# Scaling before the running maximum on VectorE, and the first down product of block 0 placed inside tile 32

**Profiler page.** One profiled execution on the slowest core, in us unless ns is written; L12 is line 12 of the kernel. 1 busy time (PEld: TensorE's weight loads), 2 busy tenths in 40 slices (PEclk: granted clock), 3 DMA queues, 4 the chain that ended last, 5 costly groups with the idle time before them and its releaser, 6 DMA issues.

```text
span 750.8 us, 14329 instructions
## 1 busy us (share of the span) xinstructions
PE 734.1 (98%) x5480; PEld 536.2 (71%) x5480; DVE 561.5 (75%) x1126; ACT 348.4 (46%) x677; POOL 99.4 (13%) x137
## 2 busy tenths in 40 slices
PE   5999999999999999999999999999999999999998
PEld 4544444444577887888768887788878887688864
DVE  5467777887789776888768885898758886577757
ACT  4788856434254542455325543255424442143424
POOL 1211377783323000000000000000000000000000
PEclk9999999999999999999999999999999999999999
DMA  8887584656646545343543335343443333453202
GB/s 311 282 282 229 179 273 141 226 171 219 208 134 172 167 155 161 114 145 99 182 134 117 127 127 172 108 155 122 141 162 102 99 100 118 128 172 104 99 29 84
DMA packets 44788, 117.33 MB, mean 156 GB/s; under 512 B 5424, under 2 KB 5680, under 8 KB 43568
## 3 DMA queue, kind: packets, MB, share of 16 engines
q1 hardware_dynamic: 44720, 116.42, 47.8%
HBM read 99.62 MB, written 16.78 MB: 155 GB/s over the span
## 4 chain that ended last, share of the span: by engine, by line
PE 76%; DVE 12%; issue 5%; ACT 4%; DMA 1%; SPq 0%; DVEq 0%; POOL 0%; ACTq 0%
PE ps_v L582 13%; PE ps_v L584 13%; PE ps_v L583 13%; PE ps_y L709 12%; PE ps_g L584 5%; PE ps_g L582 5%; PE ps_g L583 5%; DVE h L1149 2%; DVE h_max L1162 2%; ACT g L818 2%; DVE h L1227 2%; DVE xs L1058 1%; PE ps_v L775 1%; DMA q<-in_up_t_dram 1%; PE ps_v L600 1%
## 5 line engine op out<-in xcount | busy, mean ns | idle before, releaser
L582 PE MATMUL ps_v<-x_hi,w_hi 128*128 128x256 f16 x968 | 264.2, 273 | 4.4 <-DVE ps_v L1137 1.5
L583 PE MATMUL ps_v<-x_lo,w_hi 128*128 128x256 f16 x968 | 264.1, 273 | 0.0
L584 PE MATMUL ps_v<-x_hi,w_lo 128*128 128x256 f16 x968 | 264.1, 273 | 0.0
L800 ACT COPY ps_g<-ps_v 128x256 f32<-128x256 f32 x96 | 34.3, 357 | 214.4 <-PE ps_v L584 214.4
L811 ACT ACTIVATE g<-ps_g,w_unscale 128x512 f32<-128x512 f32 x128 | 87.3, 682 | 66.9 <-PE ps_g L584 66.8
L1162 DVE TENSOR_TENSOR h_max<-g,h_max 128x512 f32<-128x512 f32 x120 | 85.6, 713 | 35.5 <-ACT g L818 28.2
L818 ACT ACTIVATE g<-h 128x512 f32<-128x512 f32 x128 | 81.3, 635 | 62.2 <-DVE h L1149 61.4
L1137 DVE TENSOR_TENSOR ps_v<-ps_v,p 128x256 f32<-128x256 f32 x96 | 41.3, 431 | 90.9 <-PE ps_v L584 90.8
L582 PEld LDWEIGHTS ps_v<-x_hi,w_hi 128*128 128x128 f16 x968 | 94.8, 98 | 20.3 <-DVE ps_g L1132 2.7
L584 PE MATMUL ps_g<-x_hi,w_lo 128*128 128x256 f16 x392 | 107.4, 274 | 0.0
L582 PE MATMUL ps_g<-x_hi,w_hi 128*128 128x256 f16 x392 | 107.3, 274 | 0.0
(11 more groups left out here) (139 smaller groups left out, 925.3 us busy)
## 6 DMA issues: line engine op xcount, KB each, us to landing
w_lo<-w_lo_dram SPq DMA_DIRECT2D x96, 448.0 KB, 3.3
q<-in_up_t_dram SPq DMA_DIRECT2D x16, 512.0 KB, 4.9
xt<-in_x_cols_dram SPq DMA_DIRECT2D x8, 1024.0 KB, 5.2
res<-in_x_rows_dram SPq DMA_DIRECT2D x26, 256.0 KB, 3.6
out_dram<-res SPq DMA_DIRECT2D x26, 256.0 KB, 2.7
sums<-in_up_t_dram SPq DMA_DIRECT2D x12, 512.0 KB, 4.6
xs<-in_x_rows_dram SPq DMA_DIRECT2D x22, 256.0 KB, 3.7
w_lo_dram<-w_lo SPq DMA_DIRECT2D x16, 256.0 KB, 4.3
```

Of the source, the lines that this page charges most:

```text
L582: pe.matmul(to, w_hi[:, wh:wh + P], hi, start=start and kt == 0, stop=False, skip_group_check=True)
L583: pe.matmul(to, w_hi[:, wh:wh + P], lo, start=False, stop=False, skip_group_check=True)
L584: last = pe.matmul(to, w_lo[:, wl:wl + P], hi, start=False, stop=(kt == 1), skip_group_check=True)
```

**Old kernel.**

- median of three runs: 751.35 us (749.39 to 752.73)
- profiled execution, its own time: 752.66 us
- its span in the profile: 750.8 us
- TensorE (PE) matmul busy: 734.1 us, 98% of the span, 5480 instructions
- VectorE (DVE) busy: 561.5 us, 75%
- ScalarE (ACT) busy: 348.4 us, 46%
- GpSimd (POOL) busy: 99.4 us, 13%
- chain that ended last: PE 76%, DVE 12%, issue 5%, ACT 4%
- granted TensorE clock, 80 to 735 us: 1.00 in every stretch

**Computes.**

```
scale = cond @ norm_w.T + 1.0
ms = jnp.mean(x * x, axis=-1, keepdims=True)
h = x * (scale[:, None, :] * jax.lax.rsqrt(ms + EPS))
u = h @ up_w.T
val, gate = jnp.split(u, 2, axis=-1)
h = val * jax.nn.gelu(gate, approximate=False)
# act_quant: per row, scale = 127 / max|h|, round(h * scale)
# weight_quant: mean|w|, round to -1, 0, 1
hq = h + jax.lax.stop_gradient(act_quant(h) - h)
wq = down_w + jax.lax.stop_gradient(weight_quant(down_w) - down_w)
y = hq @ wq.T
return y + x
```

**Patch.** On TensorE, `down(0, 0)` is taken from the end of tile 31 and put into tile 32, between `first_pair(32)` and `second(32)`. On VectorE, the calls of `scaled` for the preceding block go from behind `peak_of` and `residual` to ahead of them, behind `second_val`; `rounded` stays where it was. Nothing else is touched: the same instructions run, in another order on two engines.

```diff
@@ TensorE, main loop
                 if seven_before:
                     third(n - 1)
                     gates(n - 1)
+
+                if n == 2 * J:
+                    down(b - 2, 0)
                 if seven:
                     second(n)
@@
-                if b >= 1 and j == J - 1:
+                if b >= 1 and j == J - 1 and n + 1 != 2 * J:
                     down(b - 1, 0)
@@ VectorE, main loop
                 if 1 <= n < NJ + 1 and in_seven(n - 1):
                     second_val(n - 1)
-                if n >= 2:
-                    peak_of(n - 2)
-                if b >= 2 and j < 4 and n < NJ:
-                    residual(b - 2, j, ps_y[:, j % 2, :])
+
                 k = j - Q_FIRST
                 tiles = []
                 if 1 <= b < NB and 0 <= k < len(Q_COUNT):
                     tiles = Q_ORDER[sum(Q_COUNT[:k]):sum(Q_COUNT[:k + 1])]
                 for t in tiles:
                     scaled(b - 1, t)
+                if n >= 2:
+                    peak_of(n - 2)
+                if b >= 2 and j < 4 and n < NJ:
+                    residual(b - 2, j, ps_y[:, j % 2, :])
                 if n < NJ and in_seven(n):
                     seed_gate(n)
```

**After the run.** Change in run time: -0.47%.

The changed kernel took 747.12 us, the median of six runs (746.48 to 748.39); the kernel before took 750.94 us in the same comparison (749.39 to 752.73). The ratio is 0.9953, with a 95% interval of 0.9937 to 0.9969. On 750.94 us that is 3.8 us less, between 2.3 and 4.7 us.

The account below looks back on a forecast made before the run. TensorE was taken to bound the kernel, so only its few gaps could shrink. The down quarter's 0.9 us and the scaling's 2.8 us sum to 3.7, of which 3.6 was kept: 751.35 - 3.6, about 747.8 us, range 746.2 to 749.8.

Parts of the forecast that it names:

- the term for VectorE: Moved scaling: where TensorE waits for VectorE, at most 4.5 us, of which 60 to 65% goes, 2.8 us.
- 0.9 us was forecast: Tile 32: ScalarE's copies run under the moved down product, so the 1.01 us gap between starts loses about 0.9 us.
- The estimate was 2.8 us of at most 4.5: TensorE's waits for VectorE: 1.5 us once, 1.3 in five places, 0.6 once, plus 7 x 0.16; 60 to 65% goes.
- The mis-sized term: TensorE's waits for VectorE, including 1.5 us once, counted within the 4.5 us, of which 60 to 65% was to go.
- each VectorE backlog shrinks by one or a few filled idles: VectorE ahead of TensorE's waits: scaling fills 0.4 to 0.7 us of each idle, hence 60 to 65% of 4.5 us.
- The risk that was named: Maximum and residual up to 0.9 us later make TensorE wait once in six blocks: costs 5.4 us, 753.1 us.

**Why the prediction was right.**

It forecast 747.8 us (746.2 to 749.8) against 751.35 us, a gain of 3.6 us; measured were 747.12 us against 750.94 us, 3.8 us less, 2.3 to 4.7 us by the interval. The sign and the size held, and each half of the change closed gaps in the way that was forecast; but the term for VectorE was put too high and made up of other waits than was thought, so that the total came out within 0.2 us is partly luck.

The main cause: TensorE, which works almost without a gap, lost gaps in which it had stood waiting for ScalarE and VectorE, and each closed gap shortens the kernel by its own length. In the two traces the stretches that hold these gaps are together 2.74 us shorter.

- **The down quarter fills the wait for ScalarE's copies.** 0.9 us was forecast, from starts 1.01 us apart where 0.11 is usual. The stretch with it went from 18.47 to 17.57 us, 0.90 us; with the down quarter moved alone the trace shows 0.91 us, and the time went from 750.92 to 749.88 us. Whether the quarter is worth that much beside the moved scaling is open. With the scaling moved alone the kernel took 747.84 us, 0.7 us more than with both, with intervals that overlap almost wholly, and in the traces the 0.90 us in tile 32 came back as 1.17 us more in block 2.
- **Most of the filled VectorE time is worth nothing.** The forecast said that it would only lengthen VectorE's waits for TensorE. VectorE's wait for ScalarE's absolute value fell from 28.2 to 10.2 us, its two waits for TensorE grew together by 21.5 us. With the scaling moved only from block 3 on, VectorE's wait for the absolute value fell by 6.9 us (28.2 to 21.3 us), and these blocks gained 1.1 us, as much as in the full change.
- **What counts are the few places where TensorE waited for VectorE.** The estimate was 2.8 us of at most 4.5, 60 to 65% of it. The trace shows 1.84 us: 0.75 us in the direct stage and 1.10 us in three later blocks (0.20 us printed each, 0.36 by the starts). Both went whole. In the direct stage VectorE was not only earlier by the filled idle: its chain of twelve tiny operations now ran mostly ahead of GpSimd's sums and took 3.18 us in place of 3.94 us.
- **The mis-sized term is block 2.** A share of all its waits was counted in, and its stretch stayed at 71.58 and 71.59 us: the wait of 1.55 us came back as 1.52 us. The step that failed is "each VectorE backlog shrinks by one or a few filled idles". This backlog comes from GpSimd: beside its sums two roundings of VectorE took 1.74 us in place of 0.74, and the low weight part 1.74 in place of 1.27. It was so before and after the change: the sums began 0.11 and 0.14 us ahead of the roundings, which took 1.77 and 1.74 us. With GpSimd's last sums held back until VectorE had passed, the wait was gone, the stretch 1.95 us shorter and the time 746.14 us (747.12 us without that; the intervals overlap, the trace shows the gain). With the scaling moved alone block 2 did gain 1.16 us: there the roundings began 0.03 us ahead of the sums, took 1.28 us, and the wait was 1.06 us. So this place depends on how the two engines happen to meet.
- **What made up for it** is partly the direct stage. Its wait was 0.58 us in the one trace that the forecast had, and 1.3 us in two more traces with the old order there; in the three traces with the scaling ahead of the maximum in block 1 it was zero. So this term is worth 0.75 to 1.46 us. With the larger value the traces give 3.45 us, near the median difference of 3.8; the remaining 0.4 us is within the interval and was not traced further.
- **The risk that was named** did not show. It was that the residual and the maximum, now later, would make TensorE wait; no wait of TensorE for either is printed in any trace.

The profiled executions of before and after differ by 4.27 us, more than the medians do. 1.46 us of that is a spell at a granted clock of 0.50, about 1.2 GHz, in tile 0 of the execution before, and not the change.

The Trainium skill, "SBUF — State Buffer", section "Who interferes with whom", states that VectorE and GpSimd share a pair of ports and that a VectorE instruction contends with GpSimd when it runs in a two-port mode, or when it has two inputs in SBUF and GpSimd's instruction reads SBUF, while one with a single SBUF input outside these modes does not. By that rule the trace agrees: rounding and the low weight part stretch, and the scaling, with one input in PSUM, takes 669 to 686 ns in all 128 cases after, beside GpSimd or not. For the two-port modes the same section has the later comer blocked for the whole instruction of the other; the trace does not contradict that, as one rounding took up to 0.99 us in place of 0.42, 0.57 us more, while one sum lasts 0.73 us.

**What to carry to other kernels.**

Where one engine is nearly full, list its gaps one by one: reordering another engine is worth the gaps it closes, here four or five of them, and not the idle time it fills, here 18 us. For a gap at a change of phase, look for finished work that can be moved into it: a down quarter of 3.6 us closed 0.9 us in tile 32. Then look at the whole kernel again, since a stage that starts earlier can meet another engine differently: beside the moved scaling the traces show no net gain from it. A wait behind a backlog is only shortened by its cause, so compare the durations of the same instruction there and elsewhere before counting on a share of it, and take a stage's length between the same two instructions of two traces before trusting a difference of spans.

**What the runs showed of the hardware.**

- Tiny VectorE operations were stretched most, by ratio, beside GpSimd's sums: a 128x4 operation took 0.57 us and more in place of 0.16 us, several times within one chain of twelve.
- GpSimd was stretched in turn: a 128x256 sum took up to 1.59 us beside VectorE's roundings and low weight part in block 2, in place of 0.73 us.
- The scaling of a 128x512 tile with one input in PSUM took 669 to 686 ns throughout; roundings of the same size from SBUF took 408 to 986 ns.
- The granted clock fell to 0.50, about 1.2 GHz, from about 17.4 to 20.8 us in the execution of before, while matmuls followed each other without a gap; 1 to 2 us earlier TensorE had idled 1.32 and 0.72 us. In the five other traces the clock was full from 16 to 22 us, though three of them show the same idle of 1.32 us and one of 0.48 to 0.68 us behind it. In the trace after it was 0.50 earlier, from about 12.6 to 15.9 us, behind an idle of 1.94 us that ended at 11.7 us.
